# First steps of the second attention placed among the first expert stage's last products, two units per batch moved behind their slots' other work, row statistics moved

## The diff under test

The steps of the second attention ahead of its slot loop become a generator, which is run in the block of the first expert stage. TensorE takes one step of it after each fourth chunk of the second half's down products (16 places in four tiles); at the first of these places it waits for all 17 chunks of the half. VectorE runs its first steps ahead of the output of token tiles 4 and 5, GpSimd ahead of the norm of those tiles, ScalarE at the end of its part. The bias rows and tables are loaded from the 13th chunk of the second half on, without the last 512 columns of the three bias rows and without the output bias, which follow after the 17th. In the slot loop, TensorE takes the unit of the slots 11 and 17 as the last thing of the slot, with the wait for the entries. The row statistics and the norm in the first cross attention come one slot earlier, and the row statistics in the second cross attention come behind the next queries' steps on VectorE. Buffers of the attention stages lie at other places of the memory, so that the first steps overwrite nothing that the expert stage still needs.

```diff
+
+
+def beside(steps, others):
+
+    for step in steps:
+        if step == "beside":
+            next(others, None)
+    rest(others)
...
                 last = nc.tensor.matmul(ps[:, bank, (t - first) * H:(t - first + 1) * H],
                                         hT[c][0:m, t * P:(t + 1) * P], wd[0:m, c, :],
                                         start=c == 0, stop=c == FC - 1)
+                if b and c and c % 4 == 0:
+                    if layer == 0 and t == 0 and c == 4:
+
+                        pe.wait_ge(h_ready, HB * FC)
+                    yield "beside"
             if t + 1 == first + pieces[piece][2]:
                 last.then_inc(y_ps, 1)
...
-            down(b, 0)
+            yield from down(b, 0)
...
         for n in (2, 3, 4):
+            yield "beside"
             output(n)
 
     def gpsimd(pool):
         nc.gpsimd.sem_inc(room_free, 1)
         for n, (b, tile, tiles, _) in enumerate(pieces):
+            if b and tile == 0:
+                yield "beside"
             part = slice(tile, tile + tiles)
             pool.wait_ge(var_ready, n + 1)
             norm_end(nc, g, r[:, part], mv[:, part], rstd[:, part], rows(b, tile, tiles), tiles).then_inc(room_free, 1)
 
-    def gates_used(sp):
-        sp.wait_ge(h_ready, HB * FC)
+    def gates_used(sp, chunks):
+
+        sp.wait_ge(h_ready, FC + chunks)
...
-                if b > 0 and n == Z + 2:
+                if b > 0 and n == Z + 1:
                     row_stats()
...
-                if b > 0 and n == Z + 3:
+                if b > 0 and n == Z + 2:
                     norm(b - 1)
...
@@ -1671,26 +1690,31 @@
     var_ready, xbo_ready, room_free = g.sems("d_var d_xbo d_room")
     (ck_ready,) = g.sems("d_ck")
 
-    xT = w.f32(2, HC, S)
-    qs = w.f32(3, HG * P)
-    sq = w.f32(2, HG * P)
-    rot = w.f32(2, 2, HG * P // 2)
-
-    qT, kT, v = w.f32(2, HG, S), w.f32(2, HG, NC + S), w.f32(2, NT, HG * P)
+
+    w = Carve(g.work, 12288, 15072)
+    xT0, sq, rot = w.f32(HC, S), w.f32(2, HG * P), w.f32(2, 2, HG * P // 2)
+    crot, lmax = w.f32(2, P // 2), w.f32(NC)
+    w = Carve(g.work, 6144, 8192)
+    qs, r = w.f32(3, HG * P), w.f32(NT, H)
+    v0 = Carve(g.work, 512, 1536).f32(NT, HG * P)
+    w = Carve(g.rest)
+
+    kT, qT0, ent = w.f32(2, HG, NC + S), w.f32(HG, S), w.f32(HC, P)
+    w = Carve(g.work, 1536, 6144)
+    xT1, qT1, v1 = w.f32(HC, S), w.f32(HG, S), w.f32(NT, HG * P)
+    xT, qT, v = (xT0, xT1), (qT0, qT1), (v0, v1)
     pr = w.f32(2, 384)
     pT = Carve(g.big, 5120, AT_D).f32(4, 384)
     sp2 = w.f32(2, 2, 256)
...
-        pe.wait_ge(g.d_loaded, g.d_loads * 16)
-        turn(before[0])
-        pe.wait_ge(ring_out, 1)
-        entry_weights(0)
-        project(0, 0)
-        pe.wait_ge(wl_in, 1)
-        project(0, 1)
-        pe.wait_ge(pj_out, 2)
-        entries(0)
-        project(0, 2)
-        turn(before[1])
-        pe.wait_ge(cv_in, 1)
-        project(0, 3)
-        turn(before[2])
-        turn(before[3])
-        project(0, 4)
-        turn(before[4])
-        project(0, 5)
-        turn(before[5])
+        def first_steps():
+            pe.wait_ge(g.d_loaded, g.d_loads * 16)
+            pe.wait_ge(*first_rows)
+            turn(before[0])
+            yield
+            pe.wait_ge(ring_out, 1)
+            entry_weights(0)
+            project(0, 0)
+            yield
+            pe.wait_ge(wl_in, 1)
+            project(0, 1)
+            yield
+            yield
+            pe.wait_ge(pj_out, 2)
+            entries(0)
+            yield
+            project(0, 2)
+            yield
+            turn(before[1])
+            yield
+            pe.wait_ge(cv_in, 1)
+            project(0, 3)
+            yield
+            turn(before[2])
+            yield
+            turn(before[3])
+            project(0, 4)
+            yield
+            turn(before[4])
+            yield
+            project(0, 5)
+            yield
+            turn(before[5])
+
+        if ahead is None:
+            return first_steps()
...
@@ -1910,12 +1951,9 @@
             if b is not None and head_of(n) is not None:
                 scores(b, n)
             bu, u = unit_behind(slot, 0)
-            if bu is not None:
-
-                if b + 1 < B and n == W_SLOT + 1:
-                    pe.wait_ge(wl_in, b + 2)
-                if b + 1 < B and n == E_SLOT + 1:
-                    pe.wait_ge(cv_in, b + 2)
+
+            late = b is not None and b + 1 < B and n in (W_SLOT + 1, E_SLOT + 1)
+            if bu is not None and not late:
                 project(bu, u)
...
                 turn(e)
+            if late:
+                pe.wait_ge(wl_in if n == W_SLOT + 1 else cv_in, b + 2)
+                project(bu, u)
             if b is not None and b + 1 < B and n == E_SLOT:
                 pe.wait_ge(pj_out, b * NU + n + FIRST_UNITS)
                 entries(b + 1)
...
+        def first_steps():
+            turned(before[0])
+            entry_exps(0)
+            squares(0, 0)
+            squares(0, 1)
+            entry_squares(0)
+            squares(0, 2)
+            act.wait_ge(folded, 1)
+            turned(before[1])
+            squares(0, 3)
+            for e in before[2:]:
+                turned(e)
+
+        if ahead is None:
+            return first_steps()
...
-        entry_logits(0)
-        entry_less_max()
-        dve.wait_ge(g.d_bias_loaded[0], 16)
-        bias_in(0, 0)
...
-            bias_in(0, u + 2)
+        def first_steps():
+            dve.wait_ge(g.d_rows_loaded, g.d_row_loads * 16)
+
+            for t in range(NT):
+                nc.vector.tensor_tensor(rope_q[:, t, :], rope[:, t, :], rope[:, 3, :], ALU.mult)
+                nc.vector.tensor_tensor(rope_k[:, t, :], rope[:, t, :], rope[:, 4, :], ALU.mult)
+            nc.vector.tensor_tensor(rope_c, rope[:, 2, :], rope[:, 4, :], ALU.mult)
+            nc.vector.tensor_scalar(gain[:, 0:1], gain[:, 0:1], P ** -0.5, None, ALU.mult)
+            nc.vector.memset(cvp, 0.0).then_inc(folded, 1)
+            entry_logits(0)
+            entry_less_max()
+            dve.wait_ge(g.d_bias_loaded[0], 16)
+            bias_in(0, 0)
+            entry_shares(0)
+            for c in range(HC):
+                entry_sums(0, c)
+            bias_in(0, 1)
+            norm_in(0, 0)
+            unit_normed(0, 0)
+            entries_in(0)
+            dve.wait_ge(g.d_bias_loaded[1], 16)
+            bias_in(0, 2)
+            entries_meansq(0)
+            entries_normed(0)
+            for u in (1, 2, 3):
+                norm_in(0, u)
+                unit_normed(0, u)
+                if u == 2:
+                    dve.wait_ge(g.d_bias_loaded[2], 16)
+                bias_in(0, u + 2)
+                if u == 2:
+                    yield
+
+        if ahead is None:
+            return first_steps()
+
+        dve.wait_ge(g.d_rest_loaded, 64)
         for slot in range(NSLOT):
             b, n = at_slot(slot, 0)
...
+        def first_steps():
+            unit_at(0, 0)
+            rotated_at(0, 0)
+            entries_root(0)
+            unit_at(0, 1)
+            rotated_at(0, 1)
+            entries_rotated(0)
+            for u in (2, 3):
+                unit_at(0, u)
+                rotated_at(0, u)
+
+        if ahead is None:
+            return first_steps()
...
+            else:
+                pool.wait_ge(g.d_rest_loaded, 64)
...
                 queries_in(b + 1)
+            sums(b, 0)
+            if b + 1 < B:
+                queries_meansq(b + 1)
+                queries_normed(b + 1)
             if b:
                 row_stats()
-            else:
-                sums(b, 0)
-            if b + 1 < B:
-                queries_meansq(b + 1)
-            if b:
-                sums(b, 0)
-            if b + 1 < B:
-                queries_normed(b + 1)
             sums(b, 1)
...
-            sp.dma_start(bo, d["d_bo"].partition_broadcast(P)).then_inc(s, 16)
             for n, dst, loaded in zip("bq blk blv".split(), bias, g.d_bias_loaded):
-                sp.dma_start(dst, d["d_" + n].partition_broadcast(P)).then_inc(loaded, 16)
+                sp.dma_start(dst[:, 0:1536], d["d_" + n][0:1536].partition_broadcast(P)).then_inc(loaded, 16)
+
+        def load_attn1_rest(sp):
+            s = g.d_rest_loaded
+            for n, dst in zip("bq blk blv".split(), bias):
+                sp.dma_start(dst[:, 1536:2048], d["d_" + n][1536:2048].partition_broadcast(P)).then_inc(s, 16)
+            sp.dma_start(g.d_v[11], d["d_bo"].partition_broadcast(P)).then_inc(s, 16)
...
+            c, gates_used, _, c_rows = ffn(nc, g, "c_", 0, normed)
+
+            here, g.of_part = g.of_part, []
+            attention = attn1(nc, g, c_rows)
+            g.kept, g.of_part = g.of_part, here
+            g.attention, d = attention, attention[0]
...
-                    gates_used(sp)
+                    gates_used(sp, 13)
                     load_attn1_rows(sp)
+                    gates_used(sp, FC)
```

(71 more changed lines are left out.)

58 lines of the change are left out of this document (11 added, 47 removed).

## The program it belongs to

```python
x = _layernorm(x + _L0_attn_ref(x, ...))
x = _layernorm(x + _L0_xattn_ref(x, ctx_2048, ...))   # 16 heads of 128, fp8-rounded inputs
x = _layernorm(x + _L0_ffn_ref(x, ...))               # 64 experts, top 6, capacity 128, and a shared one
x = _layernorm(x + _L1_attn_ref(x, ...))
x = _layernorm(x + _L1_xattn_ref(x, ctx_2048, ...))   # 16 heads of 16
x = _layernorm(x + _L1_ffn_ref(x, ...))               # 8 experts, top 2, and a shared one

# _L0_ffn_ref, in effect, for every token:
#   sum over its chosen experts of weight * (silu(x @ w_gate_e) * (x @ w_up_e)) @ w_down_e, plus a shared expert
# _L1_attn_ref, per sequence (16 heads of 128):
q = apply_rope(rmsnorm(x @ Wq + bq, qn_w), pos)
w_cmp = softmax((x @ Wcmp + bcmp).reshape(Bq, C, 4))            # four rows make one entry
entries = einsum('bcr,bcrh->bch', w_cmp, x.reshape(Bq, C, 4, HID))
ck = apply_rope(rmsnorm(entries @ Wk + bk, kn_w), block_ends)
cv = entries @ Wv + bv
# per head: softmax over the 8 best entries, and a softmax over a causal window of 128 rows
lk = apply_rope(rmsnorm(x @ Wlk + blk, kn_w), pos)
lv = x @ Wlv + blv
out = ((ctx_sparse + ctx_local) * 0.5) @ Wo + bo
```

## The kernel as it stood

| | |
|---|---|
| median of 3 runs | 1704.25 us (1697.73 to 1704.32) |
| the profiled execution | 1694.17 us, of which the span that the profile shows is 1692.0 us |
| mean granted TensorE clock | 0.973 of full speed |
| TensorE matmul busy | 1540.1 us, 91% of the span |
| VectorE, ScalarE, GpSimd busy | 1055.1 us (62%), 772.2 us (46%), 769.4 us (45%) |
| last down product of the first expert stage ends | 890.5 us from the span's start |
| first turn of the second attention starts | 895.03 us |
| first score products of its slot loop start | 930.18 us |

### Its profile

One profiled execution on the slowest core, in us unless ns is written; L12 is line 12 of the kernel. 1 busy time (PEld: TensorE's weight loads), 2 busy tenths in 40 slices (PEclk: granted clock), 3 DMA queues, 4 the chain that ended last, 5 costly groups with the idle time before them and its releaser, 6 DMA issues. The chain is left out here.

```text
span 1692.0 us, 23637 instructions
## 1 busy us (share of the span) xinstructions
PE 1540.1 (91%) x7335; PEld 1121.8 (66%) x7370; DVE 1055.1 (62%) x2782; ACT 772.2 (46%) x1900; POOL 769.4 (45%) x903
## 2 busy tenths in 40 slices
PE   7999769999999999999995898989989998999998
PEld 6889557787777787647463465666656667854646
DVE  4798457777777776633414777876876776653331
ACT  3566357777777777411101444444444444321010
POOL 4986245656656665301013566655755752210101
PEclk9999979999999999999997999999999999999999
DMA  8444383322331330530021000000000015000000
GB/s 307 154 186 179 138 346 128 132 91 100 125 122 54 141 133 2 218 106 1 0 89 62 1 1 1 1 1 1 1 1 1 1 63 188 1 1 1 13 1 13
DMA packets 37773, 131.35 MB, mean 78 GB/s; under 512 B 6192, under 2 KB 22833, under 8 KB 24849
## 3 DMA queue, kind: packets, MB, share of 16 engines
q1 hardware_dynamic: 37648, 129.84, 20.4%
HBM read 107.81 MB, written 22.02 MB: 77 GB/s over the span
## 5 line engine op out<-in xcount | busy, mean ns | idle before, releaser
L126 POOL TENSOR_TENSOR x_and_work<-x_and_work 128x512 f32<-128x512 f32 (+1 forms) x22 | 23.7, 1076 | 404.7 <-DVE x_and_work L118 404.2
L1797 PE MATMUL ps<-big,x_and_work 128*128 128x512 f32 x384 | 190.2, 620 | 10.7 <-DVE big L2137 7.2
L808 ACT ACTIVATE x_and_work<-ps 128x512 f32<-128x512 f32 (+1 forms) x68 | 40.6, 597 | 235.7 <-PE ps L703 235.7
L1609 POOL TENSOR_TENSOR x_and_work<-x_and_work 128x512 f32<-128x512 bf16 x64 | 73.9, 1155 | 145.9 <-DVE x_and_work L1652 145.9
L924 DVE TENSOR_TENSOR x_and_work<-ps,x_and_work 128x512 f32<-128x512 f32 (+1 forms) x66 | 45.6, 691 | 137.7 <-PE ps L709 136.9
L1822 PE MATMUL ps<-consts,x_and_work 128*128 128x128 f32 x532 | 86.3, 286 | 47.7 <-POOL x_and_work L1779 18.9
L703 PE MATMUL ps<-x_and_work,side 128*128 128x512 f32 (+1 forms) x272 | 129.7, 599 | 0.0
L1220 PE MATMUL ps<-ring,xq 128*128 128x512 f32 x384 | 117.5, 437 | 12.6 <-issue 6.1
L709 PE MATMUL ps<-x_and_work,side 128*128 128x512 f32 (+1 forms) x272 | 127.8, 592 | 0.0
L738 PE MATMUL ps<-big,x_and_work 128*128 128x256 f32 (+1 forms) x544 | 123.8, 384 | 0.0
L1822 PEld LDWEIGHTS ps<-consts,x_and_work 128*128 128x128 f32 x532 | 62.8, 145 | 90.8 <-POOL x_and_work L1779 35.8
(11 more groups left out here) (325 smaller groups left out, 4085.2 us busy)
## 6 DMA issues: line engine op xcount, KB each, us to landing
ring<-blocks SPq DMA_DIRECT2D x48, 1024.0 KB, 5.0
blocks<-ring SPq DMA_DIRECT2D x20, 1024.0 KB, 3.9
wproj<-blocks SPq DMA_DIRECT2D x8, 1024.0 KB, 12.6
side<-in_f_wg SPq DMA_DIRECT2D x2, 2112.0 KB, 11.5
side<-in_f_wu SPq DMA_DIRECT2D x2, 2112.0 KB, 15.1
big<-in_b_wproj SPq DMA_DIRECT2D x1, 4096.0 KB, 29.0
big<-in_f_wd SPq DMA_DIRECT2D x2, 2048.0 KB, 16.6
big<-in_b_wq SPq DMA_DIRECT2D x1, 2048.0 KB, 12.6
```

Source lines behind the costliest of these rows:

```text
L1609: nc.gpsimd.tensor_tensor(sp[:, pair % 2, :], ybf[:, pair % 2, :], mbf[:, pair % 2, :], ALU.add)
L1797: last = nc.tensor.matmul(ps[:, PJ_BANK[u % 2], :], xT[:, b % 2, c, t * P:(t + 1) * P], wt[:, c, cols], start=c == 0, stop=c == HC - 1)
```

## On the chip

Change in run time: -1.2%.

| | before | after |
|---|---|---|
| median, runs of the comparison | 1700.99 us (4 runs, 1697.03 to 1704.32) | 1679.13 us (4 runs, 1677.99 to 1681.23) |
| ratio, 95% interval | | 0.9875 (0.9851 to 0.9900) |
| the profiled execution, and its span | 1694.17 us, 1692.0 us | 1679.1 us, 1677.0 us |
| mean granted TensorE clock | 0.973 | 0.976 |
| TensorE matmul busy | 1540.1 us (91%) | 1532.6 us (91%) |

The kernel became 1.25% faster, 21.9 us by the medians.

What follows compares the result with a forecast made beforehand. The prediction took a chain across engines, not one engine, to bound the seam before the second attention. About 15 us there and 4 us in the slot loop summed to 19 us, giving 1685 us, range 1675 to 1695.

Steps and rivals of the forecast that it cites:

- TensorE's own work: Seam before the second attention: six units of 1.88 us, five turns of about 0.66 us and entry products, some 17 us.
- the meeting of the engines: Between the last down product and the attention's first turn: 4.5 us that stays after the change.
- stalls: Among the down products: 3 us added for steps that still hold TensorE up, the last unit above all, and leftover GpSimd norms.
- The entry products: At the seam: part of the work TensorE must do in line, included in some 17 us at the full clock.
- The step on the two units taken last in their slots: Slot loop: work put ahead of units hides some 4 us of TensorE's 10.7 us of waits; the rest returns as waits.
- the way to a slower end: Late units hold up VectorE, 18 us in all, and interleaved steps stall down products: about 1722 us; slower at 0.04.
- The moved statistics: Row statistics moved in the cross attentions: priced at nothing.
- The main step: Seam from first expert stage to second attention: laying the chain beside the down products gains about 15 of 39.7 us.

## Afterwards

### Why the prediction was right in its number and wrong in two of its steps

The prediction was 1685 us with a range of 1675 to 1695; 1679.13 us lies inside, faster by 1.25%. The forecast was a gain of 19 us; measured were 21.9.

The main cause of the gain is the one that was forecast: the first steps of the second attention run among the last down products of the expert stage instead of after them. From the start of these products to the first scores it took 70.5 us before and 50.7 us after. With the steps put behind the products again and all else of the change kept, the kernel took 1701.6 us, against 1699.9 us before; with only the overlap left of the change it took 1683.3 us, against 1698.7 us before.

*The size of that step was off.* Of the 39.7 us between the last product and the first scores the prediction kept 17 us for TensorE's own work, 4.5 us for the meeting of the engines and 3 us for stalls, and expected 15 us gained. The work measured 45.3 - 30.9 = 14.4 us, the stretch with the products after less the one before. A unit's row says 1.88 us, but the next group starts 1.72 us after it (862.15 to 863.87); a turn's says 0.60, the next starts 0.44 us after (877.65 to 878.09). Rows of pipelined matmuls overlap, and a sum over them comes out too high: six units at 1.72, five turns at 0.44 and the entry products with their short turn at 1.9 us give 14.4 us, the rows' own durations 16.9. The entry products, for which the prediction had some 2.4 of its 17 us without a row that shows them, are in the 16.9 with 2.1. Stalls there were none: TensorE was busy for 45.26 of the 45.30 us. The meeting of the engines took 5.4 instead of 4.5 us (5.1 in the five other kernels with the overlap). So 39.7 - 14.4 - 5.4 = 19.9 us.

The clock had a part in this. The 39.6 us of the first steps had a mean granted clock of 0.78 when they ran alone, and TensorE was busy for 22.4 us of them; among the products, at 1.00, the same work took 14.4 us. With the steps put behind the products again the clock was 0.83 in their 34.6 us. The Trainium skill, "TensorE: Matmul & The Clock Gate", section "HAM oscillation — how this bites in real kernels", says that waits for data between bursts of matmuls throttle the array, so that the next burst starts slow. The trace agrees.

*The step on the two units taken last in their slots had the wrong sign.* The prediction read 10.7 us of waits ahead of units as time to be hidden and counted 4 us gained. These waits did go to 0, but with the units put ahead again the kernel was faster, 1672.3 instead of 1679.1 us, and its slot loop (the second attention from its first scores to its last norm) took 500.6 instead of 507.9 us. All three kernels with the units ahead, the one before included, have a loop of 497.1 to 500.6 us, all five with the units last one of 504.8 to 514.3 us. The unit had been what TensorE did while GpSimd rotated rows for the next turns. Moved behind the turns, it left TensorE waiting for these rows, 28.3 us up to the loop's last units (15.1 us of them in the six slots with a late unit) instead of 12.2 us. The clock fell after some of these waits: the same seven turns took 1.76 instead of 0.93 us in one slot. And VectorE, which takes a unit's bias in line, waited for the six late units for 2.6 to 5.4 us each, 23.1 us in all, against 3.6 us at this line with the units ahead. That is what the prediction had named as the way to a slower end, at 3 us for each of the six slots, but hadn't put into its sum. Part of it was made up for elsewhere: 5 to 7 us of the whole reached the end. How much of that is TensorE's waiting and how much VectorE's wasn't tested apart.

*The moved statistics were priced at nothing, and were worth more than any other part but the overlap.* In the second cross attention VectorE did the row statistics of one batch ahead of the normalised queries of the next, for which TensorE waits. The waits were only 1.7 and 2.1 us, but with this order put back the clock fell from 1.00 to 0.50 behind both: eight score products took 3.76 instead of 1.89 us. The stage took 83.8 to 83.9 us in the three kernels with the overlap and the old order, and 73.7 to 73.8 us in all four with the new one. With the changed kernel's statistics in this stage alone put back the kernel took 1693.5 instead of 1679.1 us. In the profiled execution of before one of the two falls was missing, and the stage took 78.9 us, so the two traces alone showed 5.2 us; how often both falls come in the kernel before isn't shown.

*A cost that the prediction hadn't seen: the tables' new place.* GpSimd's product of rows and rotation table took 727 ns instead of 637, in the same shape. With the tables moved by one word, 4 bytes, it took 638 ns again. TensorE then waited 4.2 us less ahead of the loop's turns (48.9 against 53.1 us) and the slot loop was 3 us shorter, which the time didn't show (1678.4 against 1679.1 us).

So a gain undersized by 5 us, a cost of 5 to 7 us taken for a gain of 4, and statistics worth 5 us or more taken for 0 made up for each other. The main step was right in its mechanism; that the sum came so near the measured gain is in part luck.

What stays open: the slot loop with the units last took 507.9 us in the changed kernel and 512.6 to 514.3 us in three kernels whose loops have the same instructions. It isn't the waits ahead of turns, which sum to 53.1 us in the changed kernel and 53.3 to 53.9 us in the three. A product of a unit took 615 to 617 ns there in the mean, against 611, and one of a turn 291 to 293 ns, against 288, so the granted clock is the likely cause (0.97 against 0.96 to 0.97); what makes it fall more often there wasn't isolated. That is one reason why putting the statistics of both cross attentions back cost 20 us, of which only 10.2 are shown by the second one's stage. The first cross attention was not changed alone; it ended at 709.2 to 711.9 us in the five kernels with its new order and at 711.9 to 714.6 us in the three with its old one (before included), a difference of the size of their spread. The last stretch, from the second cross attention's last norm to the end, was some 1.9 us longer in every kernel with the new buffers: after the change TensorE was busy in it for 181.0 instead of 179.3 us, with as many products, at a mean clock of 0.98 instead of 0.99; why wasn't isolated.

### What to carry to other kernels

Where a stage ends in a long, dense run of matmuls on data that is complete, and the next begins with a chain of short steps over four engines, try laying the chain among the matmuls. Here the cost was its own TensorE time, 14.4 us, to be taken from one group's start to the next one's and not from the rows' durations, and no wait was left before the meeting of the engines. Before moving a matmul behind others to hide its wait, look at what it was filling: if the next in line waits for another engine, one wait is only traded for another. And price a wait of TensorE with the clock behind it: two waits of 1.7 and 2.1 us, where the other order waits 0.8 and 1.2 us, made a stage 10.2 us longer here.

### What the runs showed of the hardware that was not expected

- The same GpSimd product of two operands in SBUF, 128 x 256 fp32, took 637 to 639 ns or 727 to 729 ns in the mean, by the place of one operand alone: 4 bytes further on restored the lower time in all 64 instances; 128 x 128 went between 412 and 455 ns. A sum whose operands both lie in the other buffer took 726 to 727 ns before, in the changed kernel and with the table moved. What it is about the place that matters wasn't isolated.
- TensorE waited 1.7 and 2.1 us ahead of the same turns in the second cross attention, in the kernel before and in the changed one with the old order of the statistics. In the latter the granted clock fell to 0.50 behind both waits, for some 7 and 10 us; in the former it stayed at 1.00 behind the first and fell behind the second.
